# Selective-scan core of a fused embedding, Mamba and expert block: both halves of a unit are scanned first, and both products with C follow

### Which function is being tuned?

```python
def _mamba(x, in_w, conv_w, conv_b, xproj_w, dt_w, dt_b, A_log, Dp, out_w):
    ...
    dt = jax.nn.softplus(dtx @ dt_w.T + dt_b)
    A = -jnp.exp(A_log)
    dA = jnp.exp(dt[..., None] * A)
    dBu = dt[..., None] * Bm[:, :, None, :] * u[..., None]
    def step(h, inp):
        dA_t, dBu_t, C_t = inp
        h = dA_t * h + dBu_t
        y = jnp.einsum('bdn,bn->bd', h, C_t)
        return (h, y)
    ...
    _, ys = jax.lax.scan(step, h0, ...)
    y = ys.transpose(1, 0, 2) + u * Dp
    ...
# h = image and text tokens, embedded: 64 sequences of 48 tokens, width 192
h = h + attention(layernorm(h))   # one Mamba forward, one over the reversed sequence; 384 channels, 16 states
h = h + experts(layernorm(h))     # the best 2 of 8 experts for each token
```

### What does the change do?

VectorE's loop over a unit's two halves is split in two. Before, it issues scan, product, scan, product; after, scan, scan, product, product. The waits and signals of each instruction stay as they were.

```diff
                 h_in, x_in = (h, x) if d == 0 else (h[:, ::-1], x[:, ::-1])
                 v.wait_ge(da_ok, 2 * U + i + 1)
                 v.tensor_tensor_scan(h_in, h_in, x_in, 0.0, ALU.mult, ALU.add).then_inc(scan_ok, 1)
+            for i in range(2):
+                h, x = states[i][:, 0:HALF * T], half_of(ring[:, w % NRING], i)
                 v.wait_ge(scan_ok, 2 * U + i + 1)
                 v.tensor_tensor(x, h, half_of(crep[:, ng], i), ALU.mult).then_inc(hc_ok, 1)
```

### What did one profiled run look like?

How to read it: one execution, slowest core, us unless ns; L and a number is a source line. 1 busy time by engine, 2 the same in 40 slices (tenths; PEclk the granted TensorE clock), 3 DMA queues, 4 the chain that set the end, 5 groups by cost and what they waited for, 6 DMA issues and landing times. The chain is left out here.

```text
span 1753.8 us, 20749 instructions
## 1 busy us (share of the span) xinstructions
PE 1476.9 (84%) x5316; PEld 886.3 (51%) x5317; DVE 1336.2 (76%) x1536; ACT 877.0 (50%) x1926; POOL 1077.9 (61%) x634
## 2 busy tenths in 40 slices
PE   6878896988889697978979897797664999999997
PEld 4434453554445354544545454463342666666665
DVE  4599999999999999999999999999965222222222
ACT  2566566666655665656566665656511222222222
POOL 2476786887687688767767877668811333333333
PEclk9898998999889899989998998999876999999999
DMA  3413314131331413132131313214027343334332
GB/s 93 163 47 126 109 47 145 53 127 54 125 119 46 145 51 128 46 133 101 62 127 53 144 47 115 98 57 142 19 71 244 87 89 86 86 86 88 86 86 53
DMA packets 60432, 165.77 MB, mean 95 GB/s; under 512 B 17086, under 2 KB 29100, under 8 KB 60364
## 3 DMA queue, kind: packets, MB, share of 16 engines
q1 hardware_dynamic: 47642, 147.92, 24.7%
q0 software_dynamic: 12144, 16.13, 5.2%
q10 hardware_dynamic: 578, 0.99, 0.2%
HBM read 152.98 MB, written 12.03 MB: 94 GB/s over the span
## 5 line engine op out<-in xcount | busy, mean ns | idle before, releaser
L650 POOL TENSOR_TENSOR ring<-dtu,brep 128x1536 f32<-128x1536 f32 x191 | 657.6, 3447 | 264.0 <-DVE states L669 165.4
L681 PE MATMUL py<-ring,ident 128*128 128x384 f32 x1536 | 596.4, 537 | 133.8 <-ACT yg L694 109.9
L669 DVE TENSOR_TENSOR_SCAN states<-states,ring 128x768 f32<-128x768 f32 x384 | 673.6, 1754 | 17.2 <-issue 7.2
L681 PEld LDWEIGHTS py<-ring,ident 128*128 128x128 f32 x1536 | 310.8, 209 | 392.4 <-issue 138.3
L635 ACT ACTIVATE states<-dt_,aneg 128x376 f32<-128x376 f32 x768 | 406.3, 560 | 0.1
L671 DVE TENSOR_TENSOR ring<-states,crep 128x768 f32<-128x768 f32 x384 | 367.4, 957 | 13.2
L632 ACT ACTIVATE states<-zero_cols 128x16 f32<-128x16 f32 x384 | 70.7, 184 | 409.2 <-DVE ring L671 406.1
L1500 DVE COPY yidx<-place 128x1 int32 (+1 forms) x56 | 8.5, 153 | 243.4 <-DMA out_tokens<-ys,yidx 243.3
L1427 POOL DMA_INDIRECT xs<-x_scratch,yidx x56 | 55.5, 991 | 213.2 <-DVE yweight L1506 164.5
L470 PE MATMUL pf<-xT,wxz 97*128 97x384 f32 (+1 forms) x384 | 151.4, 535 | 26.8 <-ACT zs L485 25.9
L1454 PE MATMUL gu<-w,xsT 128*128 x440 | 155.0, 496 | 5.0 <-issue 4.4
(11 more groups left out here) (234 smaller groups left out, 1517.5 us busy)
## 6 DMA issues: line engine op xcount, KB each, us to landing
brep<-b_c_rows SPq DMA_DIRECT2D x64, 768.0 KB, 4.1
crep<-b_c_rows SPq DMA_DIRECT2D x64, 768.0 KB, 5.8
rest<-in_w_rest SPq DMA_DIRECT2D x55, 384.0 KB, 3.2
w<-in_w SPq DMA_DIRECT2D x8, 768.0 KB, 7.5
wd<-in_wd SPq DMA_DIRECT2D x8, 576.0 KB, 7.8
ptok<-in_p_tok SPq DMA_DIRECT2D x8, 384.0 KB, 7.2
pT<-in_p_T SPq DMA_DIRECT2D x7, 384.0 KB, 7.4
out_tokens<-h SPq DMA_DIRECT2D x8, 288.0 KB, 2.2
```

Source lines behind the costliest of these rows:

```text
L650: gp.tensor_tensor(ring[:, w % NRING], dtu[:, d, o, :].unsqueeze(1).to_broadcast([128, GN, T]), brep[:, ng], ALU.mult).then_inc(dbu_ok, 1)
L669: v.tensor_tensor_scan(h_in, h_in, x_in, 0.0, ALU.mult, ALU.add).then_inc(scan_ok, 1)
L681: mm = pe.matmul(py[:, 0:T], ident[:], ring[:, w % NRING, i, :], start=(ng == 0 and i == 0), stop=False)
```

### What were the times without the change?

| | before |
|---|---|
| measured time, median of 3 | 1757.7 us |
| span of the profiled execution | 1753.8 us |
| VectorE busy, whole span | 1336.2 us (76%) |
| TensorE matmuls busy | 1476.9 us (84%) |
| ScalarE busy | 877.0 us (50%) |
| GpSimd busy | 1077.9 us (61%) |
| busy in 300 to 500 us: VectorE / TensorE / ScalarE / GpSimd | 193.56 / 174.00 / 124.84 / 156.21 us of 200 |
| busy in 700 to 900 us: the same | 191.10 / 174.12 / 124.53 / 150.56 us of 200 |

### What did the forecast say?

VectorE, busy over 95% until the experts start, was taken to bound the kernel; +28 us in 128 direct units and -15 us in 64 others sum to +13 us, some more through TensorE: 1770 us, 1750 to 1790.

### Faster or slower?

Run time went up by 0.61%.

| | before | after |
|---|---|---|
| measured time, median | 1757.7 us | 1769.54 us |
| ratio to the kernel before | | 1.0061 (95% interval 1.0047 to 1.0075) |
| span of the profiled execution | 1753.8 us | 1768.0 us |
| VectorE busy | 1336.2 us | 1307.1 us |
| VectorE's waits for the decays | 6.9 us, 11 times | 72.6 us, 141 times |

What follows compares the result with a forecast made beforehand.

Steps and rivals of the forecast that it cites:

- hidden: In 8 of 24 slots, 64 units, VectorE's own other work covers the wait for ScalarE's decays: 0.24 us less per unit.
- The second term: The 64 units where VectorE's own other work covers the wait for ScalarE: 64 x -0.24 = -15 us.
- some more: Extra time, unsized, where TensorE receives both halves late and all its later work shifts.
- The other side: Faster if ScalarE's wait is hidden in many more slots than 8 or handover is shorter: about 1741 us; chance 0.19.

### Why was the prediction right, and where its sizes were off?

The main cause of the measured outcome is a wait that the new order creates: the next unit's first scan needs decays that ScalarE may write only after the first half's product, and with both products at the end of the unit there is too little work between the two. VectorE's waits for ScalarE's decays rose from 6.9 us (11 times) to 72.6 us (141 times). All its idle time before scans rose by 57.4 us, from 17.2 to 74.6, more than the 42.3 us that the new order saves, and the kernel went from 1757.7 to 1769.54 us.

- **The time.** The forecast was 1770 us (1750 to 1790) and slower. Measured: 1769.54 us, ratio 1.0061 (1.0047 to 1.0075).
- **What the order saves.** The prediction took 0.24 us per unit from the overlap of neighbours that don't depend on each other, 46 us over 192 units. VectorE's busy time fell by 29.1 us and its idle time before products by 13.2 us, together 42.3 us, and 2.9 us more without the addition told below, which grew. Part of the gain was also measured alone: with the new order only in the 8 slots of 24 where VectorE has other work behind the unit, the kernel took 1747.33 us, ratio 0.9941 (0.9923 to 0.9959).
- **What the order costs.** The prediction built a direct unit, one that VectorE begins straight after the one ahead, of 5.56 us from ScalarE's chain: product, 0.03 us, 1.19 us of decays, 0.04 us, scan. The sequences are worked on in 8 groups of 24 such units, a slot for each; groups 2 to 5 run in a loop, and the other four are written out in the program. The trace shows 5.51 us in the loop and 5.66 us in the groups written out, against 5.33 before. The 0.05 us less in the loop are spread over its terms: a product takes 0.94 us, not 0.96, scan and product overlap by 0.09, not 0.08, and the chain takes 1.25, not 1.26. That ScalarE's chain sets this time was tested by a dose: splitting the first half's exponentials made its decays 0.37 us longer, and the changed kernel lost 46.6 us more, with the wait ahead of a scan up from 0.38 to 0.75 us. The old order lost only 7.8 us by the same dose, because there the other half's scan and product cover the decays.
- **How many units.** The prediction counted 16 slots of 24 as direct and 8 as hidden. The slots came out so: +26.9 us in the 16 where it said +28, and -12.2 us in the 8 where it said -15. The second term was mis-sized by 3 us, and not in the units themselves: up to the other work behind it such a unit took 5.04 us by the median instead of 5.33, and the 64 of them 15.8 us less. What came after gave some back. In some places a wait for the decays stays even behind the other work: 0.5 us in one of the 8 groups in slots 2, 5, 7 and 21, and 0.1 to 0.5 us in four of them in slot 3. And the addition for the step sizes that follows the unit in slots 9 and 21 (L590, two inputs from SBUF) grew from 1579 to 1764 ns, 2.9 us over 16 of them: it now starts earlier beside GpSimd's long operation, and all 15 that start beside one end 1.21 to 1.22 us after it.
- **What it said of TensorE.** It allowed "some more", without a number, for the late first half's products at TensorE. There was nothing to be seen of it: the two slot sums account for 14.7 us of a 14.2 us longer span, and TensorE's waits for these products are no term of it. VectorE has no wait for the inputs that GpSimd writes after TensorE has freed the ring. The kernel with the new order in 8 slots delays products in the same way there and is faster.
- **What it missed.** It took one hand-over time for the whole kernel. In the written-out groups the two hand-overs cost 0.09 and 0.13 us and in the loop 0.04 and 0.03. With the extra waits left out or moved to an earlier instruction, the written-out units fell from 5.66 to 5.51 us, and the changed kernel from 1769.54 to 1756.36 us, ratio 0.9993 (0.998 to 1.0007) to the kernel before. About 8.5 us of this gain lie in the written-out groups; 4.5 us lie at the three turns of the loop, where VectorE's idle time fell for a reason that stays open. That the forecast came within 1 us of the time is in part luck: its 5.56 us fits neither kind of group and lies between the two lengths.
- **The other side.** It named a wait that is hidden in many more slots, with about 1741 us. The waits stood in 141 places, so this didn't come.

### What carries over to other kernels?

When a buffer passes back and forth between two engines, price an order of operations by the shortest stretch from its release to its next use, not only by the busy time of the engine that bounds: here the 0.86 us that the second product still had to run were left to cover 1.25 us. Use the shorter order only where something else covers the wait. And once such a hand-over is on the path, look at the waits on the two instructions that make it: put waits that are long satisfied on an earlier instruction of the engine.

### What did the runs show of the hardware that was not expected?

- **Two waits on one instruction cost time even when one is long satisfied.** With two or three waits on the instruction the hand-over took 0.09 us (VectorE to ScalarE) and 0.13 us (ScalarE to VectorE), with one 0.03 to 0.04 us. The Trainium skill, page "Perfetto Trace Analysis", section "Identifying Dependency Chains", says that an instruction that waits on several engines may have semaphore instructions inserted ahead of it with the additional conditions. The traces agree: in the written-out groups the sequencer of VectorE shows such an instruction of about 50 ns at the wait for the decays, 96 times, and ScalarE's one of 17 ns at the wait for the product. It is the inserted instruction that holds the wait that ends last, and in the unit shown its parts add up to the difference: on ScalarE 0.03 us to it, 0.02 for it and 0.04 to the operation, on VectorE 0.04, 0.05 and 0.04. In the old order the same waits cost nothing, since no unit ended on them (5.33 us in all groups).
- **A product with both inputs in SBUF is held up by GpSimd.** With the scan's output moved from PSUM to SBUF a product of 957 ns took 1789 ns on average in the old order, and 2077 instead of 943 in the new one, and the kernel took 2047.39 and 2110.77 us. Of the products that start while GpSimd computes, 275 of 306 in the new order end 0.80 to 0.83 us after that GpSimd operation. The addition at L590, which also reads two tensors in SBUF, takes 1348 ns at the shortest and 2278 at the longest in the kernel before; the long ones all end 1.21 to 1.22 us after the GpSimd operation beside which they started.
- **A split activation costs more than its elements.** Four exponentials of 188 elements took 1.43 us where two of 376 took 1.06, so each further one costs about 0.18 us. The step from the short operation for the 16 starting columns to the next is only 0.12 us, and 0.10 had been worked out from it.
